# The order of the first loads, signals and weight splits in an attention and expert kernel

**Profiler page.** The page is one execution under the profiler, slowest core; times in us unless marked ns, Lnnn a source line. Parts: engine busy times, 40 slices in busy tenths (PEclk is TensorE's granted clock), DMA queues, the critical chain, the costliest instruction groups (busy, mean ns, idle before and its releaser), DMA issues.

```text
span 247.4 us, 8489 instructions; the slowest of 8 cores (243.4 to 247.4 us)
## 1 busy us (share of the span) xinstructions
PE 232.1 (94%) x3065; PEld 171.5 (69%) x3065; DVE 179.1 (72%) x317; ACT 151.6 (61%) x231; POOL 169.8 (69%) x136
## 2 busy tenths in 40 slices
PE   6599979999999999999999999999997799899995
PEld 6554536566756766665675656888997677889994
DVE  0859687868988888878978799846478479583433
ACT  2359757467576666766667656666552375667671
POOL 5637598989949678487775879893346137776562
PEclk9979999999999999999999999999999799999999
DMA  4914455608205514420700610000000000000000
GB/s 126 294 42 98 119 128 171 238 4 189 88 3 128 154 38 127 117 87 17 179 1 3 156 39 3 3 3 3 3 4 0 4 1 3 0 4 25 3 3 21
DMA packets 10263, 16.26 MB, mean 66 GB/s; under 512 B 1896, under 2 KB 5744, under 8 KB 10224
## 3 DMA queue, kind: packets, MB, share of 16 engines
q1 hardware_dynamic: 9680, 15.55, 23.6%
q10 hardware_dynamic: 544, 0.18, 0.3%
HBM read 7.06 MB, written 0.26 MB: 30 GB/s over the span
## 4 chain that ended last, share of the span: by engine, by line
PE 72%; DVE 10%; issue 7%; ACT 5%; DMA 2%; POOL 1%; ACTq 1%; DVEq 1%; POOLq 0%
PE psum L536 10%; PE psum L532 10%; PE psum L496 10%; PE psum L573 6%; PE psum L575 5%; PE psum L571 5%; PE psum L742 3%; PE psum L744 2%; PE psum L743 2%; PE psum L723 2%; PE psum L719 2%; PE psum L720 2%; DMA xb<-x 2%; PE psum L460 2%; PE psum L463 1%
## 5 line engine op out<-in xcount | busy, mean ns | idle before, releaser
L1015 POOL TENSOR_TENSOR probs_lo<-probs 128x1024 f16<-128x1024 f32 x48 | 96.9, 2027 | 37.8 <-ACT probs L879 37.6
L1107 DVE TENSOR_REDUCE mcol<-psum 128x1 f32<-128x1024 f32 x64 | 77.1, 1220 | 12.9 <-PE psum L496 12.3
L879 ACT ACTIVATE probs<-psum 128x1024 f32<-128x1024 f32 x64 | 65.5, 1024 | 29.9 <-PE psum L532 27.4
L571 PE MATMUL psum<-v_ext,probs 128*128 128x65 f16 x512 | 53.9, 193 | 0.0
L573 PE MATMUL psum<-v_ext,probs 128*128 128x64 f16 x512 | 53.9, 195 | 0.0
L575 PE MATMUL psum<-v_ext,probs_lo 128*128 128x65 f16 x512 | 53.8, 192 | 0.0
L571 PEld LDWEIGHTS psum<-v_ext,probs 128*128 128x128 bf16 x512 | 47.9, 97 | 5.8 <-issue 0.3
L573 PEld LDWEIGHTS psum<-v_ext,probs 128*128 128x128 bf16 x512 | 47.8, 97 | 5.4
L575 PEld LDWEIGHTS psum<-v_ext,probs_lo 128*128 128x128 f16 x512 | 47.7, 99 | 0.0
L1030 POOL TENSOR_TENSOR h_lo<-h 128x256 f16<-128x256 f32 x48 | 29.6, 626 | 15.8 <-ACT h L913 14.8
L536 PE MATMUL psum<-q_both,k_stack 128*128 128x512 f16 (+1 forms) x160 | 38.1, 336 | 0.6 <-DVE mcol L1107 0.5
(11 more groups left out here) (117 smaller groups left out, 437.9 us busy)
## 6 DMA issues: line engine op xcount, KB each, us to landing
stage<-late SPq DMA_DIRECT2D x9, 512.0 KB, 4.8
k_stack<-k_nat SPq DMA_DIRECT2D x28, 128.0 KB, 2.3
k_one<-k_nat SPq DMA_DIRECT2D x14, 128.0 KB, 2.4
q_both<-q_nat SPq DMA_DIRECT2D x14, 128.0 KB, 2.4
stage<-w_rest SPq DMA_DIRECT2D x3, 384.0 KB, 8.5
q_both<-q_nat SPq DMA_DIRECT2D x14, 64.0 KB, 2.2
xb<-x SPq DMA_DIRECT2D x2, 256.0 KB, 5.2
stage<-w_first SPq DMA_DIRECT2D x2, 128.0 KB, 5.5
```

The lines of the kernel that those rows point to most:

```text
L571: pe.matmul(o, ph, v[:, 0:HEAD + 1], start=(kt == 0 and t == 0), stop=False, skip_group_check=True)
L879: nc.scalar.activation(probs[:, g % RING, :], unit_banks(("scores", g)).rearrange("p a b -> p (a b)"), ACT.Exp, scale=SCALE).then_inc(s_ex ...
L1015: nc.gpsimd.tensor_tensor(probs_lo[:, g % RING, :], p, high_half(p), ALU.subtract).then_inc(s_lop, 1)
L1107: nc.vector.reduce_max(mcol[:, pair % 2, h, t:t + 1], unit_banks(("max", m)), AX.XY).then_inc(s_red, 1)
```

**Starting point.**

| | before |
|---|---|
| median of 3 runs | 247.78 us (247.33 to 248.68) |
| the profiled execution | 249.06 us |
| its span, slowest core (core 0) | 247.4 us; the 8 cores 243.4 to 247.4 us |
| busy, TensorE / VectorE / GpSimd / ScalarE | 94% / 72% / 69% / 61% of the span |
| TensorE busy from 0 to 8, 8 to 16, 16 to 24 us | 6.09, 4.77, 7.91 us of 8 |
| TensorE busy from 24 to 32, 32 to 40, 40 to 48 us | 7.32, 6.69, 7.97 us of 8 |
| TensorE busy from 48 to 80 us | 31.83 us of 32 |
| GpSimd busy from 24 to 32, 32 to 40, 40 to 48 us | 4.79, 7.28, 7.68 us of 8 |
| granted TensorE clock from 8 to 16 us | 0.79 of full speed; 1.00 in the other stretches here |

**Computes.**

```python
x = L0_attn_x                       # (4, 1024, 128), 16 heads of 64
z = _layernorm(x)
q = einsum('bsd,dhk->bshk', z, Wq) + bq        # k, v alike
attn = softmax(einsum('bqhk,bshk->bhqs', q, k) * scale)
attn_out = einsum('bqhk,hkd->bqd', einsum('bhqs,bshk->bqhk', attn, v), Wo) + bo
x = x + layernorm(z + attn_out) * gamma + beta
x = x + _L0_ffn_ref(_layernorm(x), ...)        # router, top 2 of 8 experts
return x
```

**Patch.** The loads of the first key and query weights and of the bias columns move from ScalarE's queue to SyncE's, behind the two loads of x. VectorE signals each normalised tile by itself, and each transpose waits for its own tile instead of for a group of four. The lows of pair 0's key and query weights go from GpSimd to VectorE, behind the normalisation. ScalarE's high parts of the other first weights come after those of x, and the high parts of the 768 other columns go from ScalarE to GpSimd, which makes each just ahead of its low part.

```diff
         def sync_program(sp):
             for i in range(2):
                 sp.dma_start(xb[:, QT * i:QT * (i + 1), :], dram["x"][:, QT * i:QT * (i + 1), :]).then_inc(s_x[i], 16)
+            sp.dma_start(stage[:, 0:2, 0:P], dram["w_first"][:, 0:2, 0:P]).then_inc(s_w0, 16)
+            sp.dma_start(cols[:], dram["cols"]).then_inc(s_cols, 16)
             sp.dma_start(stage[:, 0:2, P:WF], dram["w_first"][:, 0:2, P:WF]).then_inc(s_w0r, 16)
...
             for i in range(2):
-                pe.wait_ge(s_xn[i], 1)
                 for t in range(QT):
+                    pe.wait_ge(s_xn, QT * i + t + 1)
                     ins = pe.transpose(psum[:, i, t * P:(t + 1) * P], xn[:, QT * i + t, :], ident[:])
                 ins.then_inc(s_xT, 1)
                 keep_warm(WARM_BETWEEN[i])
...
         def scalar_program(act):
-            act.dma_start(stage[:, 0:2, 0:P], dram["w_first"][:, 0:2, 0:P]).then_inc(s_w0, 16)
-            act.dma_start(cols[:], dram["cols"]).then_inc(s_cols, 16)
...
-            def weights_high(part, n):
-                c = first_columns(n) if part == 0 else slice(WF, HK)
-                act.wait_ge(*((s_w0r, 32) if part == 0 else (s_w1[n], 16)))
+            def weights_high(n):
+                c = first_columns(n)
+                act.wait_ge(s_w0r, 32)
                 nc.scalar.activation(w_hi[:, n, c], stage[:, n, c], ACT.Copy).then_inc(s_wh, 1)
...
             act.wait_ge(s_w0, 16)
             weights_twice_high(0)
             weights_twice_high(1)
-            for n in range(3):
-                weights_high(0, n)
             x_high(0)
             x_high(1)
-            weights_high(1, 0)
+            for n in range(3):
+                weights_high(n)
             act.wait_ge(s_cols, 16)
             for i in range(10):
                 projection_high(FIRST[i])
             rows_of_max(0, 0)
-            weights_high(1, 1)
-            weights_high(1, 2)
             projection_high(FIRST[10])
...
-            def weights_twice_low(n):
-                pool.wait_ge(s_w0h, n + 1)
-                nc.gpsimd.tensor_tensor(w0_lo[:, n, :, :, :], pair0_twice(n), w0_hi[:, n, :, :, :],
-                                        ALU.subtract).then_inc(s_w0l, 1)
-
-            def weights_low(part, n, i):
+            def weights_high(n):
+                pool.wait_ge(s_w1[n], 16)
+                nc.gpsimd.tensor_copy(w_hi[:, n, WF:HK], stage[:, n, WF:HK]).then_inc(s_whp, 1)
+
+            def weights_low(part, n):
                 c = first_columns(n) if part == 0 else slice(WF, HK)
-                pool.wait_ge(s_wh, i)
+                pool.wait_ge(*((s_wh, 1 + n) if part == 0 else (s_whp, 1 + n)))
                 nc.gpsimd.tensor_tensor(w_lo[:, n, c], stage[:, n, c], w_hi[:, n, c], ALU.subtract).then_inc(s_wl, 1)
...
             first_root(0)
-            weights_twice_low(0)
             first_root(1)
-            weights_twice_low(1)
+            pool.wait_ge(s_w0l, 2)
             for n in range(3):
-                weights_low(0, n, 1 + n)
-            weights_low(1, 0, 4)
+                weights_low(0, n)
+            weights_high(0)
+            weights_low(1, 0)
             for what in BY_POOL[:4]:
                 projection_low(what)
-            weights_low(1, 1, 5)
+            weights_high(1)
+            weights_low(1, 1)
             projection_low(BY_POOL[4])
-            weights_low(1, 2, 6)
+            weights_high(2)
+            weights_low(1, 2)
...
             def normalise(i):
                 dve.wait_ge(s_rstd, i + 1)
                 for t in range(QT * i, QT * (i + 1)):
-                    ins = nc.vector.tensor_scalar(xn[:, t, :], xb[:, t, :], mv[:, t, 0:1], rstd[:, t:t + 1],
-                                                  ALU.subtract, ALU.mult)
-                ins.then_inc(s_xn[i], 1)
+                    nc.vector.tensor_scalar(xn[:, t, :], xb[:, t, :], mv[:, t, 0:1], rstd[:, t:t + 1],
+                                            ALU.subtract, ALU.mult).then_inc(s_xn, 1)
...
+            def weights_twice_low(n):
+                dve.wait_ge(s_w0h, n + 1)
+                nc.vector.tensor_tensor(w0_lo[:, n, :, :, :], pair0_twice(n), w0_hi[:, n, :, :, :],
+                                        ALU.subtract).then_inc(s_w0l, 1)
+
             statistics(0)
             statistics(1)
             normalise(0)
             normalise(1)
+            weights_twice_low(0)
             x_low(0)
+            weights_twice_low(1)
             x_low(1)
```

More of the change, by code:

```diff
@@ L264, in build_program @@
         s_var, s_rstd = sem("ln1_variance"), sem("ln1_rstd")
-        s_xn = [sem(f"ln1_done{i}") for i in range(2)]
+        s_xn = sem("ln1_tile_done")
         s_xT, s_xTh, s_xTl = sem("xT_in_psum"), sem("xT_hi_ready"), sem("xT_lo_ready")
         s_w0h, s_w0l = sem("w0_hi_ready"), sem("w0_lo_ready")
-        s_wh, s_wl = sem("w_hi_ready"), sem("w_lo_ready")
+        s_wh, s_whp, s_wl = sem("w_hi_ready"), sem("w_hi_by_gpsimd"), sem("w_lo_ready")
         s_lwh, s_lwl = sem("late_hi_ready"), sem("late_lo_ready")
@@ L989, in add_rows @@
                 pool.wait_ge(s_xT, 2)
-                pool.wait_ge(s_xn[0], 1)
+                pool.wait_ge(s_xn, QT)
                 own = slice(0, QT)
```

**After the run.** The edit cost 7.0% of the run time.

The changed kernel takes 265.56 us (median of 5, 264.25 to 265.9) against 248.61 us before (median of 5): ratio 1.0696, 95% interval 1.0666 to 1.0726, 7% slower. In each of its 5 executions two to eight cores had a mean granted TensorE clock of 0.87 to 0.89.

A forecast was written before the change was run, and what follows sets the result against it. The serial start was to save 2.0 us (0.3 + 0.9 + 0.8); GpSimd, hardly idle in the stage behind, decides the shift, about 2.2 us in all, passed on by a busy TensorE: 245.5 us, range 243.9 to 247.3 us.

The forecast's parts named there:

- The step that failed: TensorE over 99% busy from 40 to 80 us, so savings in the first 32 us reach the end nearly whole.
- The way to the other side: GpSimd copies well over 2 us each, or slowing VectorE, delay the probabilities' lows: about 249.2 us; slower by over 0.5%: 0.07.
- the 1.64 us that was allowed for them: GpSimd's three added 768-column copies: at up to the subtraction's 1.64 us each, 4.9 us, partly into its idle time.
- The sum of the start: Up to the first projection: 0.3 + 0.9 + 0.8 = 2.0 us saved.
- x earlier by 0.3 us: Opening wait of 4.92 us for x: 0.3 us less without 128 KB of key and query weights moving beside it.
- The second normalisation shorter by 0.9 us: Start: 2.01 us against the first's 1.10; about 0.9 us goes as GpSimd's weight subtractions beside it move to VectorE.
- Three of four transposes hidden, 0.8 us: Four second transposes (1.09 us) waited for all four tiles; signalled one by one, three hide, about 0.8 us.
- 0.2 to 0.5 us for a third matmul held back by VectorE's new lows: First projections: two 256-column lows ahead of VectorE's two x lows can delay the third matmul 0.2 to 0.5 us.
- 2.2 us of gain: Whole shift: GpSimd reaches the probabilities' first low 1.5 to 2.5 us earlier and decides it, about 2.2 us in all.

**Why the prediction was wrong.**

**The main cause.** Forecast were 245.5 us, with 243.9 to 247.3 us as the range; measured were 265.56 us, 7% more than before. The changed kernel is slower because the granted TensorE clock falls on two to eight cores, in the profiled execution on two, to 0.81 from about 15 to about 174 us: with a mean of 0.885 and 0.886 these two took 262.4 and 262.6 us, the others 241.6 to 243.6 us. What makes the fall likely is GpSimd's first conversion of 768 weight columns (0.82 us) and the subtraction behind it (1.65 us), put beside the first projections after these had been moved forward. Shown by one edit: with these two operations moved behind the first four lows of the projections, and nothing else changed, the kernel took 245.34 us, 1.3% faster than before, and kept its clock in 4 of 4 executions. With both operations in place the clock fell in all 5 executions of the changed kernel, and in 3 of 4 with fewer filler matmuls at the start. With only the subtraction moved the kernel took 245.44 us and kept its clock in 4 of 4, though on another chip, on which the changed kernel was not timed.

**The step that failed.** "From 40 to 80 us TensorE is over 99% busy, so what the start saves should reach the end nearly whole." Busy, yes: from 80 to 120 us of the changed kernel TensorE is busy for 40.00 of 40 us on core 2, where the clock fell, and on core 0, where it did not. But the step took the granted clock of the kernel before, 1.00, as a fixed property of that stage, and at 0.81 the same busy time does less: 482 matmuls against 552. In a stage that TensorE bounds this cost some 20 us (262.4 and 262.6 us of span against 241.6 to 243.6 us), six times the 3.2 us by which the change with the two operations moved beat the kernel before.

**The way to the other side was the wrong one.** The prediction saw the danger in long GpSimd copies (well over 2 us each) that would delay the lows of the probabilities. The copies took 0.82 us, half of the 1.64 us that was allowed for them, and those lows began at 27.37 us even on a core with the low clock (before, at 31.80 us on the slowest core and at 29.15 us on core 4). The danger lay not in how long GpSimd took but in where its work stood.

**The sum of the start was about right, partly by luck.** The first projection's first matmul began at 11.88 to 14.71 us on the eight cores before and at 10.03 to 11.37 us after; the middle of the cores went from about 12.5 to 10.8 us, 1.7 us against the 2.0 us forecast. By its terms:

- x earlier by 0.3 us: its first half was in use at 4.6 us before and 4.4 us after (middle of the cores), 0.2 us.
- The second normalisation shorter by 0.9 us: from 2.01 to 1.11 us, as forecast, now that no GpSimd subtraction of weights stands beside it. The SBUF — State Buffer page of the Trainium skill, in "Who interferes with whom", states that VectorE and GpSimd share a port pair and that a `tensor_scalar` can contend for it, under conditions that it names; the 2.01 and 1.11 us of this case agree.
- Three of four transposes hidden, 0.8 us: this term was mis-sized. It was read from 1.09 us on the slowest core, whose clock was 0.50 just then; on the seven others the four took 0.63 us. From the end of the normalisation to the first projection these seven took 1.05 to 1.06 us before, and the cores took 0.72 to 0.97 us after: a gain of 0.1 to 0.3 us.
- Not in the sum: VectorE's step between the statistics and the second root also stood beside a GpSimd subtraction. It took 0.44 to 0.45 us on five of the eight cores before and 0.17 us after, some 0.3 us, which made up for part of the mis-sized term.
- Against it, 0.2 to 0.5 us for a third matmul held back by VectorE's new lows: not seen. It began 0.21 us after the second, as before (0.22 us).

With the two GpSimd operations moved, where the clock holds, the 245.34 us lie 0.2 us from the forecast of 245.5 us, though not for its reasons alone: 2.2 us of gain were forecast and 3.2 us measured. Much of it is the slowest core, whose span was 247.4 us before and is 243.6 us there, while the fastest went only from 243.4 to 242.2 us. On that slowest core x had come late, TensorE had stood idle for over 2 us, and the clock was 0.50 from 13 to 16 us.

**Rivals that fell.** That an unbroken TensorE does it: the kernel before with its gaps filled by filler matmuls took 247.89 us and kept its clock in 10 of 10 executions, and the changed kernel with GpSimd's two operations moved was as unbroken (6.00 us of 6 from 2 to 8 us) and kept it in 4 of 4. That the moved conversions do it wherever they stand: all three on GpSimd, a few microseconds later, cost nothing. That the move does it without the earlier start: in the kernel before it took 248.19 us with the clock kept in 11 of 11.

**What stays open.** Why these 2.5 us of GpSimd work matter was not measured. TensorE, VectorE and ScalarE were as busy from 8 to 16 us with the fall as without it (7.91, 6.95 and about 6 us of 8), GpSimd 5.15 us against 3.23 us; that the sum of the engines' current decides is argued only. What one core does cannot decide it alone: in the same execution core 4 had the same 5.15 us of GpSimd work and kept its clock. Nor was the work told apart from the pause that it fills. Right ahead of the lows of the first keys GpSimd idled for 1.3 us or more on every core in the traces of the kernel before and of five of the six variants; in the changed kernel it idled there on no core. The sixth, with fewer filler matmuls, lost its clock in 3 of 4 executions; in its one trace, where the clock stayed, GpSimd idled there on one core only, for 0.34 us.

The TensorE: Matmul & The Clock Gate page of the Trainium skill, in Part 1, "Seeing it yourself", tells of a peak-current limiter that sets the clock to 13/16, 0.8125, and holds it while the load lasts. The 0.81 held from 15 to 174 us agree with that. By the page a whole die is taken down; here cores 2 and 3 ran at 0.81 while cores 0 and 1 of the same die stayed at 1.00, and in every execution of the changed kernel the cores fell in pairs. The page would have a sustained dense all-core kernel run at that clock anyway; the kernel before kept a mean of 0.97 to 1.00 on all cores in 34 of the 35 executions of which the clock is known.

Why the clock comes back between 173 and 174 us, with TensorE still busy for 2.00 of 2 us, is open too. So is whether the rare fall without the GpSimd work in that place is the same one: with the high parts back on ScalarE 1 of 7 executions had it, but there all four cores of one die fell, to a mean of 0.82 to 0.86 (267.1 to 274.0 us), lower than the 0.87 to 0.89 of the changed kernel's pairs.

**What to carry to other kernels.**

When the stage behind a change is bound by TensorE, its clock is a term of the sum: look at the span and the granted clock of every core first, since busy shares do not show a lower clock (40.00 us of 40 at 0.81 and at 1.00 here). If some cores of an execution are much slower at a lower clock and the others faster than before, do not undo the whole change; find when the clock fell, list what each engine ran in the microseconds ahead of it, and move work off that spot. Here a reordering of two GpSimd operations turned 7% slower into 1.3% faster.

**What was not expected of the hardware.**

- A fall of the clock to 0.81 that starts at about 15 us and lasts for some 158 us, with TensorE busy all along; the same attention ran at 1.00 on other cores of the same execution, one of which had done the same work up to then.
- It strikes pairs of cores: 2 and 3 in one execution; 0, 1, 4 and 5 in another; 0 to 5 in a third; all eight in two.
- GpSimd's conversion of 128x768 from float32 to float16 took 0.82 us, half of its subtraction of the same size (1.64 us), and as long as ScalarE's (0.83 us).
